# Linear attention on one core: attended values with tokens on the partitions, and one ScalarE copy moved within the step

## The edit

The masked summaries of the two batches of a pair are kept in two buffers of 136 columns per half (128 value columns and 8 key-sum columns, one per head), and one attend per pair uses the queries as the stationary operand, so that tokens come out on the partitions. The denominators are 128 x 2 x 8, and are multiplied in by a broadcast. The attended values are then turned by two TensorE transposes, gated, and projected one step later than before. The projection's output lies in another PSUM bank, and TensorE's wait for the residual sum moves from step 6 to step 9. In ScalarE's body the high part of the context rows comes behind that of the turned rows and no longer at the end of the step.

```diff
-        kv = sb("kv", [P, DC, P])
-        ks = sb("ks", [P, DC, P])
+        NH = P // HD
+        kvs = [sb(f"kvs{h}", [P, DC, P + NH]) for h in range(2)]
...
-        den = sb("den", [P, DC, P])
+        den = sb("den", [P, DC, NH])
+        att = sb("att", [P, DC, P])
...
+        att_view = ps_y[:, :].rearrange("p (k d) -> p k d", k=DC)[:, :, 0:P + NH]
+        head_cols = mem["head_mask"][:, :].rearrange("p (g e) -> p g e", e=HD)[:, :, 0]
...
-            def attend(b, h, pairs):
-                pe.wait_ge(kv_ready, b + 1)
+            def attend(pairs):
+                pe.wait_ge(kv_ready, pairs * 2)
                 pe.wait_ge(q_ready, pairs)
-                cols = slice(h * HALF, (h + 1) * HALF)
                 for k in range(DC):
-                    nc.tensor.matmul(y_view[:, k, 0, cols], kv[:, k, :], qT[:, k, cols], start=True, stop=True)
-                    last = nc.tensor.matmul(y_view[:, k, 1, cols], ks[:, k, :], qT[:, k, cols], start=True, stop=True)
+                    for h in range(2):
+                        cols = slice(h * HALF, (h + 1) * HALF)
+                        last = nc.tensor.matmul(att_view[cols, k, :], qT[:, k, cols], kvs[h][:, k, :], start=True, stop=True)
                 last.then_inc(att_done, 1)
+
+            def turn_attention(pairs):
+                pe.wait_ge(att_ready, pairs)
+                for k in range(DC):
+                    last = nc.tensor.transpose(ps_y[:, k * P:(k + 1) * P], att[:, k, :], mem["ident"][:, :])
+                last.then_inc(attT_done, 1)
 
             def project_out(pairs):
                 pe.wait_ge(ag_ready, pairs)
                 for k in range(DC):
-                    last = nc.tensor.matmul(ps_x[:, 0:D], ag[:, k, :], mem["woT"][:, k, :], start=k == 0, stop=k == DC - 1)
+                    last = nc.tensor.matmul(ps_y[:, D:2 * D], ag[:, k, :], mem["woT"][:, k, :], start=k == 0, stop=k == DC - 1)
                 last.then_inc(out_done, 1)
...
                         elif j == 2:
-                            attend(p * 2 - 1, 1, p)
-                        elif j == 5:
+                            attend(p)
+                        elif j == 4:
+                            turn_attention(p)
+                        elif j == 6:
                             project_out(p)
                     if j == NJ:
                         if first:
                             pe.wait_ge(w_copied, 4)
-                        else:
-                            pe.wait_ge(x_ready, p)
                         sums_transpose(p * 2)
...
                     elif j == NJ + 3:
                         if not first:
-                            pe.wait_ge(ag_ready, p)
+                            pe.wait_ge(x_ready, p)
                         queries_gates(p)
-                    elif j == NJ + 5:
-                        attend(p * 2, 0, p + 1)
...
                     if not (last and j + AHEAD_T >= JP):
                         context_high(p, j + AHEAD_T)
+                    if not (last and j + AHEAD_K >= JP):
+                        row_high(p, j + AHEAD_K)
                     if not (last and j + 1 >= JP):
                         feature_high(p, j + 1)
                     if not (last and j + AHEAD_K >= JP):
                         key_exp(p, j + AHEAD_K)
-                        row_high(p, j + AHEAD_K)
...
-            def spread_summary(b):
+            def spread_summary(b, h):
                 if isinstance(b, int) and b == 0:
                     dve.wait_ge(mask_steps, 4)
                 dve.wait_ge(kv_done, b + 1)
+                to = kvs[h]
+                nc.vector.tensor_tensor(to[:, :, 0:P], ps_x[:, 0:D].rearrange("p (k d) -> p k d", k=DC),
+                                        mem["head_mask"][:, :].unsqueeze(1).to_broadcast([P, DC, P]), ALU.mult)
                 for k in range(DC):
-                    nc.vector.tensor_tensor(kv[:, k, :], ps_x[:, k * P:(k + 1) * P], mem["head_mask"][:, :], ALU.mult)
-                    last = nc.vector.tensor_scalar(ks[:, k, :], mem["head_mask"][:, :], gsum[:, k, D:D + 1], None, ALU.mult)
+                    last = nc.vector.tensor_scalar(to[:, k, P:P + NH], head_cols, gsum[:, k, D:D + 1], None, ALU.mult)
                 last.then_inc(kv_ready, 1)
 
-            ATT_STEPS = 5
-
-            def denominators(q):
-                dve.wait_ge(att_done, q * 2 + 2)
-                nc.vector.tensor_scalar(den[:, :, :], y_view[:, :, 1, :], ATT_EPS, None, ALU.add).then_inc(att_step, 1)
+            ATT_STEPS = 2
+
+            def attention(q):
+                dve.wait_ge(att_done, q + 1)
+                nc.vector.tensor_scalar(den[:, :, :], att_view[:, :, P:P + NH], ATT_EPS, None, ALU.add).then_inc(att_step, 1)
                 dve.wait_ge(att_step, q * ATT_STEPS + 1)
-                nc.vector.reciprocal(den[:, 0, :], den[:, 0, :]).then_inc(att_step, 1)
+                nc.vector.reciprocal(den[:, :, :], den[:, :, :]).then_inc(att_step, 1)
+                dve.wait_ge(att_step, q * ATT_STEPS + 2)
+                nc.vector.tensor_tensor(att[:, :, :].rearrange("p k (g e) -> p k g e", e=HD),
+                                        att_view[:, :, 0:P].rearrange("p k (g e) -> p k g e", e=HD),
+                                        den[:, :, :].unsqueeze(3).to_broadcast([P, DC, NH, HD]), ALU.mult).then_inc(att_ready, 1)
 
             def gated(q):
-                nc.vector.reciprocal(den[:, 1, :], den[:, 1, :]).then_inc(att_step, 1)
-                dve.wait_ge(att_step, q * ATT_STEPS + 3)
-                nc.vector.tensor_tensor(ag[:, :, :], y_view[:, :, 0, :], den[:, :, :], ALU.mult).then_inc(att_step, 1)
-                dve.wait_ge(att_step, q * ATT_STEPS + 4)
-                nc.vector.tensor_tensor(ag[:, :, :], ag[:, :, :], gate[:, :, :], ALU.mult).then_inc(ag_ready, 1)
-                nc.vector.engine_nop().then_inc(att_step, 1)
+                dve.wait_ge(attT_done, q + 1)
+                nc.vector.tensor_tensor(ag[:, :, :], ps_y[:, 0:D].rearrange("p (k d) -> p k d", k=DC), gate[:, :, :], ALU.mult)\
+                    .then_inc(ag_ready, 1)
...
                     if not first:
                         if j == 3:
-                            denominators(p - 1)
-                        elif j == 4:
+                            attention(p - 1)
+                        elif j == 5:
                             gated(p - 1)
-                        elif j == NJ:
+                        elif j == NJ + 1:
                             residual(p - 1)
```

More of the change, by code:

```diff
@@ L150, in linear_attention @@
         att_done, att_step, ag_ready = sem("att_done"), sem("att_step"), sem("gated_ready")
+        att_ready, attT_done = sem("att_ready"), sem("attT_done")
         out_done, x_ready = sem("out_done"), sem("x1_ready")
@@ L468, in _ @@
             summary(B - 1)
-            attend(B - 1, 1, NP)
+            attend(NP)
+            turn_attention(NP)
             project_out(NP)
@@ L645, in residual @@
             def residual(q):
                 dve.wait_ge(out_done, q + 1)
-                nc.vector.tensor_tensor(mem["xs"][:, q, :], ps_x[:, 0:D], mem["xs"][:, q, :], ALU.add).then_inc(x_ready, 1)
+                nc.vector.tensor_tensor(mem["xs"][:, q, :], ps_y[:, D:2 * D], mem["xs"][:, q, :], ALU.add).then_inc(x_ready, 1)
                 dve.wait_ge(x_ready, q + 1)
@@ L684, in body @@
                     if j == 2 and not first:
-                        spread_summary(p * 2 - 1)
+                        spread_summary(p * 2 - 1, 1)
                     elif j == NJ + 2:
-                        spread_summary(p * 2)
+                        spread_summary(p * 2, 0)
                     if not (last and j + 1 >= JP):
@@ L730, in _ @@
             over_pairs(dve, body)
-            spread_summary(B - 1)
-            denominators(NP - 1)
+            spread_summary(B - 1, 1)
+            attention(NP - 1)
             gated(NP - 1)
```

## The computation

```python
# B, L, S, D = 32, 56, 1500, 256; 16 heads of 16
q = feature_map(layernorm(x) @ Wq.T)          # feature_map: x + 1 where x > 0, else exp(x)
gate = sigmoid(layernorm(x) @ Wg.T + bg)
k, v = split(ctx_2048 @ Wkv.T); k = feature_map(k)
kv_summary = einsum('bhsd,bhse->bhde', k, v)
k_sum = k.sum(axis=-2)
z = 1.0 / (einsum('bhld,bhd->bhl', q, k_sum)[..., None] + 1e-6)
attn = einsum('bhld,bhde->bhle', q, kv_summary) * z
x = x + (attn * gate) @ Wo.T
# then: mixture of experts, softmax attention over ctx_2048, a quantised network (not touched)
```

## Where the time went without the edit

| what | value |
|---|---|
| time, median of 3 | 1540.55 us |
| time of the profiled execution | 1540.37 us |
| its span | 1538.6 us |
| TensorE busy, whole span | 1379.9 us (90%) |
| VectorE / ScalarE / GpSimd busy, whole span | 1267.9 / 987.2 / 676.6 us |
| 60 to 740 us: TensorE, VectorE, ScalarE, GpSimd busy | 648.35, 591.35, 547.72, 341.65 of 680 us |
| 60 to 740 us: granted clock, DMA share | 1.00, 0.75 |
| 60 to 740 us: VectorE reciprocals of the denominators | 15.2 us (x16) and 14.9 us (x16) |
| 60 to 740 us: VectorE masks of the summary (line 625) | 16.6 us (x63, mean 264 ns) |
| 60 to 740 us: VectorE low part of the features (line 618) | x183, mean 968 ns |

### Its profile

How to read it: one execution, slowest core, us unless ns; L and a number is a source line. 1 busy time by engine, 2 the same in 40 slices (tenths; PEclk the granted TensorE clock), 3 DMA queues, 4 the chain that set the end, 5 groups by cost and what they waited for, 6 DMA issues and landing times. The chain is left out here.

```text
span 1538.6 us, 35702 instructions
## 1 busy us (share of the span) xinstructions
PE 1379.9 (90%) x11215; PEld 1231.8 (80%) x11215; DVE 1267.9 (82%) x2989; ACT 987.2 (64%) x2085; POOL 676.6 (44%) x952
## 2 busy tenths in 40 slices
PE   7899999999999999999628999999996799999994
PEld 6899999999999999999518999999994455555552
DVE  5888888888888888898688999999964677777774
ACT  5777888887878888877417777777752333333331
POOL 3355554555455545544344444454423334334321
PEclk9999999999999999999658999999997999999997
DMA  7678777878777777785054766767656799999960
GB/s 168 165 203 221 205 221 203 222 201 222 203 222 205 221 204 220 204 223 139 13 206 149 239 214 219 240 197 244 205 157 157 192 253 256 249 259 259 243 175 10
DMA packets 174679, 308.19 MB, mean 200 GB/s; under 512 B 13556, under 2 KB 123468, under 8 KB 174633
## 3 DMA queue, kind: packets, MB, share of 16 engines
q1 hardware_dynamic: 165369, 292.42, 67.2%
q0 software_dynamic: 3552, 9.70, 3.0%
q10 hardware_dynamic: 5712, 5.51, 1.0%
HBM read 250.96 MB, written 56.62 MB: 200 GB/s over the span
## 5 line engine op out<-in xcount | busy, mean ns | idle before, releaser
L268 POOL TENSOR_TENSOR ctx_lo<-ctx_first,ctx_hi 125x512 fp32r<-125x512 f32 x192 | 238.6, 1243 | 369.3 <-ACT ctx_hi L503 369.3
L55 PE MATMUL ps_k<-wk_hi,cT_hi 128*128 128x256 f32 x768 | 230.0, 299 | 18.1 <-POOL cT_lo L276 13.1
L618 DVE TENSOR_TENSOR fk_lo<-fk,fk_hi 125x512 fp32r<-125x512 f32 x192 | 184.0, 958 | 55.1 <-ACT fk_hi L511 51.8
L56 PE MATMUL ps_k<-wk_lo,cT_hi 128*128 128x256 f32 x768 | 215.1, 280 | 0.0
L57 PE MATMUL ps_k<-wk_hi,cT_lo 128*128 128x256 f32 x768 | 215.1, 280 | 0.0
L511 ACT ACTIVATE fk_hi<-fk 125x512 fp32r<-125x512 f32 x192 | 120.5, 627 | 119.6 <-DVE fk L612 119.6
L1158 POOL CAST wo_hi<-wo 128x256 fp32r<-128x256 f32 x231 | 110.7, 484 | 173.6 <-PE ps_h L57 173.5
L55 PEld LDWEIGHTS ps_k<-wk_hi,cT_hi 128*128 128x128 f32 x768 | 145.8, 190 | 27.7 <-issue 25.3
L1274 ACT ACTIVATE ex_h<-ps_h,bias 128x256 f32<-128x256 f32 x231 | 110.2, 477 | 74.1 <-PE ps_h L57 68.4
L57 PEld LDWEIGHTS ps_k<-wk_hi,cT_lo 128*128 128x128 f32 x768 | 146.0, 190 | 0.0
L56 PEld LDWEIGHTS ps_k<-wk_lo,cT_hi 128*128 128x128 f32 x768 | 145.9, 190 | 0.0
(11 more groups left out here) (329 smaller groups left out, 4366.0 us busy)
## 6 DMA issues: line engine op xcount, KB each, us to landing
ctxT<-squares SPq DMA_DIRECT2D x240, 192.0 KB, 3.2
cT_in<-ctxT SPq DMA_DIRECT2D x60, 768.0 KB, 4.7
ctx_first<-in_ctx SPq DMA_DIRECT2D x63, 672.0 KB
wi<-in_L_ffn_Wi SPq DMA_DIRECT2D x21, 1408.0 KB, 7.9
wo<-in_L_ffn_Wo SPq DMA_DIRECT2D x21, 1408.0 KB, 9.3
cT_back<-ctxT SPq DMA_DIRECT2D x30, 768.0 KB, 5.9
ctx_second<-in_ctx SPq DMA_DIRECT2D x24, 896.0 KB
c_ctx<-in_ctx SPq DMA_DIRECT2D x24, 896.0 KB
```

The lines of the kernel that those rows point to most:

```text
L55: nc.tensor.matmul(out, lhs[0], rhs[0], start=start, stop=False)
L56: nc.tensor.matmul(out, lhs[0], rhs[1], start=False, stop=False)
L268: nc.gpsimd.tensor_tensor(mem["ctx_lo"][:, j % 3, :, 0:D], rows(j), mem["ctx_hi"][:, j % 3, :, 0:D], ALU.subtract).then_inc(clo_done, 1)
L618: nc.vector.tensor_tensor(fk_lo[:, j % 2], fk[:, j % 2], fk_hi[:, j % 2], ALU.subtract).then_inc(flo_done, 1)
```

## A guess before measuring

The prediction took TensorE to bound the stage, busy for 648 of 680 us. Its terms, 8 us of small pieces, 22 of waits and 8 hidden by modelled matmul ends, sum to 38 us: 1502 us, range 1488 to 1520.

## On the chip

Change in run time: -0.83%.

The changed kernel takes 1526.79 us (median of 5 runs, 1525.12 to 1530.09) against 1540.55 us before: a ratio of 0.9917, with a 95% interval of 0.9900 to 0.9934. It is faster by 13.8 us, where 38 us were forecast; the time lies outside the range of 1488 to 1520 us. The profiled execution has a span of 1525.0 us.

What follows compares the result with a forecast made beforehand.

Steps and rivals of the forecast that it cites:

- TensorE is the bound, and its own pieces shrink: TensorE busy 648 of 680 us; one attend at 0.9 us replaces two, two transposes added: 8 us less over 16 pairs.
- The residual wait goes: TensorE's wait for the residual sum, 5.2 us in 680, goes since it moves behind the residual.
- the forecast's slower case: GpSimd's subtractions collide more with VectorE's, and TensorE waits for the residual in step 9: 1 us more a pair, 1556 us; chance 0.03.
- Three quarters of the waits for the low parts go, because VectorE and ScalarE were late behind bursts of small work: TensorE's waits for low parts of turned context (17.8 us) and features (4.2); with the residual's, three quarters of 27 go.
- the 22 us of waits: Three quarters or more of TensorE's 27 us of waits in 680, the residual sum's included, expected to go.
- the 8 us hidden behind modelled ends: Some 8 us more gained in TensorE's waits, because modelled matmul ends hide part of each gap.
- the pair of 44.6 us: Length of a pair in the stage, from a step of 680/183 = 3.7 us.
- the 54 us that the forecast set beside its sum: The gain for a pair without any gap, given as more than the forecast's sum of 38 us.
- The new order brings the turned rows' high part 0.6 us earlier: The turned rows' high part comes right behind the exponential, 0.6 us earlier, helping remove TensorE's waits.
- Slower, because GpSimd's subtractions collide more with VectorE's: GpSimd's subtractions, started earlier, collide more with VectorE's (968 ns mean, fastest 680); 1 us more a pair, 1556 us; chance 0.03.

## Looking back

### Why the gain was a third of the forecast

**The main cause.** The change makes the kernel faster by 13.8 us. It takes small pieces from TensorE, which bounds the stage, 0.8 us a pair by the timelines, and one wait, for the residual sum; but waits for VectorE came in that one's place, and a pair got 0.5 us shorter, where the forecast needed 2.4. It is not faster by 38 us, because GpSimd's subtraction for the context rows goes on colliding with VectorE's two subtractions, `cT_lo` (the low part of the turned context) and `fk_lo` (that of the features), and these then come late to TensorE. With GpSimd's subtraction, at its full size, held back until VectorE's `fk_lo` is done, the same changed kernel took 1506.0 us, 20.8 us less, and TensorE's waits for VectorE's two low parts fell from 18.9 to 1.7 us in a stretch of 680 us.

**TensorE is the bound, and its own pieces shrink: held, and undersized.** The forecast was 0.5 us less a pair, 8 us in all. The two attends of a pair took 0.81 us each; the one attend now takes 0.67 us, and the two transposes add 0.14 us where no wait follows them (in the kernel with the new attention alone, from 529.00 to 529.14 us). That is 1.62 - 0.81 = 0.8 us a pair, 13 us over 16 pairs. The forecast had put the attend at 0.9 us and the transposes with their start at 0.25 us.

**The residual wait goes: held.** 5.2 us in 680 before, none after; nor did the later projection open a wait in step 9, as the forecast's slower case had it.

**Three quarters of the waits for the low parts go, because VectorE and ScalarE were late behind bursts of small work: this step failed.** With the residual's wait, TensorE's waits were 28.3 us in 680 before and 27.8 after: of the 22 us of waits and the 8 us hidden behind modelled ends, nothing came on top of what the residual gave. The step misread its row: of the 17.8 us before the key matmuls, 13.1 were waits for GpSimd's `cT_lo`, and only 4.7 for VectorE's. GpSimd's part did fall, to 8.2 us, but the waits for VectorE's `cT_lo` and `fk_lo` rose from 10.0 to 18.9 us. The masks and reciprocals did shrink, from 64.7 to 18.4 us of VectorE's time. The other instructions took it back: `cT_lo`, 717 to 940 ns over 90, is 20 us, and the limit on the query exponentials, 286 to 1248 ns over 16, is 15 us, against 9 us that the queries' norm won (1334 to 703 ns over 15). VectorE's busy time in the stretch fell by no more than 20 us, from 591 to 571. The waits weren't set by how much VectorE had to do, but by when GpSimd ran beside it. (Two smaller terms: the pair of 44.6 us is too long, since the last step ends before 740 us, and the timeline gives 44.0; and no row gives the 54 us that the forecast set beside its sum.)

**The new order brings the turned rows' high part 0.6 us earlier: true, and no gain.** With the new order on the old attention the kernel took 1574.3 us, 34.9 us more than before. The two high copies now follow each other, and GpSimd's row subtraction, released by the second, lies on VectorE's `cT_lo`, released by the first. Counted in the timelines from 100 to 700 us: of VectorE's `cT_lo`, 27 of 81 started under a GpSimd instruction before, all in its last 0.25 us, and none took more than 0.80 us. After the change 28 of 83 started with 0.65 us or more of GpSimd's instruction still to run; they took 1.45 us on the average, the others 0.68. But the old order was no better for the new attention: with ScalarE's row copy put back to the end of the step, the changed kernel took 1529.8 us, and the intervals overlap. There VectorE's `cT_lo` stayed at 735 ns, and TensorE waited 28.1 us for GpSimd's `cT_lo` instead, which stood in GpSimd's queue behind the row subtraction.

**"Slower, because GpSimd's subtractions collide more with VectorE's", the forecast's rival: the right mechanism with the wrong sign of the total.** It was given 3 in 100, with 1 us a pair. Its clue stood in the trace of before: `fk_lo` had a mean of 968 ns and a shortest of 0.67 us, 68 of its 163 starts between 100 and 700 us fell under a GpSimd instruction, and these took 1.36 us on the average. A smaller subtraction bears this out: with GpSimd's row subtraction over half the columns, `fk_lo` fell to 786 ns and the kernel to 1505.5 us. The forecast should have asked of each wait that it meant to remove whether a collision made it; it named the collision only for what would be added.

The Trainium skill, in "SBUF — State Buffer", section "SBUF: two separate sides", says that VectorE and GpSimd share one pair of ports as an exclusive lock, and that whichever starts first holds it for its whole instruction while the other stands still: GpSimd, or VectorE in a two-port mode, or VectorE with two SBUF inputs against a GpSimd instruction that reads SBUF. By that rule, the traces agree: VectorE's subtraction of two SBUF tiles takes 0.68 us alone, and under a GpSimd instruction what that one still has to run and 0.55 us more (0.24 and 0.78 us, 0.84 and 1.39, 1.15 and 1.70), while its feature step, which reads PSUM, stays at 0.65 us.

**What stays open.** With GpSimd held back, 12.1 us of waits for GpSimd's own `cT_lo` are left, and ScalarE waits 18.9 us for the fetched rows. With the fetch freed of its wait on the stores, the changed kernel took 1526.9 us, the same; a kernel with that and the held-back subtraction was not run. Nor was the kernel before with GpSimd held back, so how much of the 20.8 us the old attention would have gained too is open. The 13 us of the small pieces are worked out from timelines, not measured alone: the kernel with the new attention and the old order was 9.7 us faster than the one before (1529.8 against 1539.5 beside it), with its waits changed as well.

### What to carry to other kernels

When an engine is late, split its mean durations into the shortest and the rest before pricing what is taken from it: here a mean of 968 ns over a shortest of 670 was a neighbour's work, and did not shrink with its own. Where GpSimd has more slack than VectorE (361 and 571 us busy of 680 here), give GpSimd's instruction a wait that starts it beside VectorE's transposes and PSUM reads. One such wait, for VectorE's `fk_lo`, was worth 20.8 us, more than the whole change; a wait for VectorE's `cT_lo`, the subtraction before it, in every second step, cost 11 us. An order that frees an input sooner also starts its consumers sooner: ask what they will run into.

### What the runs showed of the hardware

- What a collision costs VectorE is what GpSimd has left. In the traces of seven of the kernels, between 100 and 700 us, all 781 of VectorE's subtractions of two SBUF tiles that started with more than 0.2 us of a GpSimd instruction to run ended 0.53 to 0.57 us after it.
- So a VectorE instruction of 0.3 us suffers as much as a long one: the limit on a 128 x 256 tile took 286 ns on the average before and 1248 in the changed kernel, over four times as long. All 14 between 100 and 700 us started with 1.15 to 1.17 us of GpSimd's 1.21 to run, and took 1.31.
- Both sides can lose: GpSimd's row subtraction, 1.20 us mostly, took 1.66 us at 523.20 us in the changed kernel, where VectorE's `fk_lo` (0.83 us at 522.96) was already running; it ended 1.07 us after `fk_lo` did.
- VectorE's block transposes (415 to 419 ns) and its feature step, which reads PSUM (653 to 659 ns), had nearly the same means in every trace, whatever ran beside them.
